# Row 0's attention moved ahead of the first experts, and the folds' chunks scaled by two engines

### Which function is being tuned?

```python
x = L0_attn_x
xn = _layernorm(x)
s = attn0(xn)              # 16 heads, pre/post mix of heads, top 8 of 16+512 scores, softmax
g = silu(ffn0(xn))         # gating softmax, 2 of 8 experts: silu(h1 * h3) @ W2 + b2, then @ Wf + bf
x = x + s * g
xn = _layernorm(x)
s = attn1(xn)              # one head, weights 128 x 128 over channels
g = silu(ffn1(xn))         # 2 of 8 experts with capacity: relu(x @ W1 + b1) @ W2 + b2
x = x + s * g
def attn0(x):
    q, k, v = heads(x @ Wq), heads(x @ Wk), heads(x @ Wv)
    k, v = concat(mem_k, k), concat(mem_v, v)
    dots = einsum('bhij,hk->bkij', q @ k.T * scale, pre_proj)      # causal mask, 8 largest kept
    attn = einsum('bhij,hk->bkij', softmax(dots), post_proj)
    return merge(attn @ v) @ Wo + bo
```

### What was edited?

The order of the work becomes: routing and folds, 24 of the 64 indirect stores, row 0's attention with the other 40 stores between its units (five per step of two heads), the first experts, then rows 1 to 7. Row 0's gathers, gate and sum are taken into row 1, beside row 1's own. Chunks of even folds are scaled by VectorE and those of odd folds by ScalarE (four activations each, into spare buffers); two folds begin before the routing is done. In row 0 the keys come from plain fp32 products (one matmul of mt_all and xnT in place of three of split halves); the splits of mt_all run in row 1. The experts' weights W1 and W3 are loaded after the folds, into buffers of their own, and are split by ScalarE and VectorE in row 0 (ScalarE and GpSimd before). The folds of W2, b2 and the biases come after row 0. The clearing of the second slots and the small loads come later as well, and x1_all is loaded row by row during the experts.

```diff
+        SCATTERS0 = B * PICKS
+        SCATTERS0_AHEAD = 24
+        SCATTER0_AT = (1, 2, 4, 5, 7)
...
+            sp.dma_start(bo_row[:, 0, :], row(bo)).then_inc(loaded_n, 16)
+            sp.wait_ge(consts, 1)
+            sp.dma_start(x0_slots.rearrange("(p r) c -> p (r c)", p=P).rearrange("p (k n) -> p k n", n=T),
+                         flat(sg).unsqueeze(1).to_broadcast([P, SLOTS0 * C // P // T, T])).then_inc(slots0_cleared, 16)
+
+            sp.wait_ge(chunk_read, FOLDS * HC)
+            sp.wait_ge(su_pe, R_COPIED)
+            for a, half in enumerate((h1, hu, ht, hh)):
+                for i, w in enumerate((W1, W3)):
+                    sp.dma_start(half[:, :, i * HID0:(i + 1) * HID0], w[2 * a:2 * a + 2].rearrange("e p n -> p e n")
+                                 ).then_inc(raw_in[a], 16)
+            sp.wait_ge(xnT_ps.sem, xnT_ps.at(0, 1))
+            sp.dma_start(flat(xn), xn_all[:, 1, :]).then_inc(xn_loaded.sem, 16)
+            small = [(wf, Wf), (b2T, b2), (bf_b[:, :], row(bf).partition_broadcast(P)), (qkv_raw, qkv_w), (projT[:, :], proj_w),
...
-            sp.dma_start(x_slots.rearrange("(p r) c -> p (r c)", p=P).rearrange("p (k n) -> p k n", n=T),
-                         flat(sg).unsqueeze(1).to_broadcast([P, SLOTS * C // P // T, T])).then_inc(slots_cleared, 16)
...
+            def scatter0(i):
+                r, n = divmod(i, PICKS)
+                pool.indirect_dma_start(
+                    out=x0_slots, out_offset=bass.IndirectOffsetOnAxis(ap=take0[:, r, n:n + 1], axis=0),
+                    in_=xn_all[:, r, (n % NT) * C:(n % NT + 1) * C], in_offset=None).then_inc(scattered0, 16)
...
+            ROOT_AT = {1: (2, 5)}
+            ROOT1_AT = {1: (4, 1)}
+            PICKS_AT = {1: ((6, 3), (6, 4), (6, 5), (6, 6), (6, 7))}
+            SCATTERS_AT = {1: tuple((7, u) for u in range(UNITS))}
+            PUT0_AT = {1: (2, 0)}
+            GATHERS0_AT = {1: ((2, 1), (2, 3), (2, 6), (3, 3), (3, 6), (4, 1), (4, 3), (4, 6))}
...
+                tail, last = b > 0, b == B - 1
                 routing = picks(b) if tail else None
+                gathers_at = GATHERS0_AT.get(b, tuple((it, u) for it in (1, 2, 3, 4) for u in (3, 6)))
+                scatters_at = SCATTERS_AT.get(b, SCATTER_AT)
                 for it in range(NIT):
                     for u in range(UNITS):
-                        if it or u or tail:
+                        if it or u or b > 1:
                             norm(it, u - 1)
-                        if not tail and it + 1 < NIT and u in (2, 5):
+                        if b == 0 and u in SCATTER0_AT:
+                            scatter0(SCATTERS0_AHEAD + len(SCATTER0_AT) * it + SCATTER0_AT.index(u))
+                        if b == 1 and it + 1 < NIT and u in (2, 5):
                             split_m(it + 1, int(u == 5))
+                        if b == 1 and 1 <= it * UNITS + u <= PICKS:
+                            gather0(it * UNITS + u - 1)
...
+            for i in range(SCATTERS0_AHEAD):
+                scatter0(i)
+            pool.wait_ge(g_split, 1)
+            next_g(0, 0)
+            row(0)
+            normalise(1, 0, -1)
...
+            pool.wait_ge(up0_ps, DUOS0)
+            split_m(0, 0)
+            split_m(0, 1)
+            next_g(0, 0)
+            take_puts(0)
+            for half in range(2):
+                pool.wait_ge(y0_stored[half], 16 * (GROUPS0 // 2))
+            pool.wait_ge(slots_cleared, 16)
+            for b in range(1, B):
+                row(b)
...
+            def evict(f):
+
+                act.wait_ge(chunk_read, HC * (f + 1))
+                dst, scale, at = (mt_all, float(DH) ** -0.5, 2 * f) if f < 4 else (n_all, 1.0, 2 * (f - 4))
+                act.activation(dst[:, at:at + 2, :, :].rearrange("p a k c -> p (a k c)"), bank(f % 2), ACT.Copy, scale=scale
+                               ).then_inc(fold_copied, 1)
+
+            def scale_chunk(f, c):
+
+                src, col, k = (wqT, pre_col, 4 * f) if f < 4 else (wo_sb, post_col, 4 * (f - 4))
+                if f >= 3:
+                    act.wait_ge(chunk_read, HC * (f - 2) + c + 1)
+                for j in range(4):
+                    ins = act.activation(spare[c][:, j * C:(j + 1) * C], src[:, c, :], ACT.Copy, scale=col[:, c, k + j:k + j + 1])
+                ins.then_inc(chunk_ready[1], 1)
...
+            evict(0)
+            for c in range(HC):
+                scale_chunk(3, c)
+            evict(1)
+            evict(2)
+            copied(mem_qk, bank(4)[:, 0:2 * C], 1)
+            for c in range(HC):
+                scale_chunk(5, c)
+            evict(3)
+            copied(g_hl[:, :, :, 0, :], bank(3)[:, 0:H * NM].rearrange("p (a k m) -> p a k m", a=NIT, k=2), G_COPIED)
+            evict(4)
+            for c in range(HC):
+                scale_chunk(7, c)
+            evict(5)
+            copied(r_all[:, :, :].rearrange("p a c -> p (a c)"), mb[:, 0:2 * C], R_COPIED)
+            evict(6)
+
+            def high13(e):
+                act.wait_ge(raw_in[e // 2], 32)
+                act.activation(w13_hl[:, e, 0, :], raw13[e], ACT.Copy).then_inc(w13_high, 1)
...
+            def scale_chunks(f):
+
+                src, col, k = (wqT, pre_col, 4 * f) if f < 4 else (wo_sb, post_col, 4 * (f - 4))
+                for c in range(HC):
+                    if f:
+                        dve.wait_ge(chunk_read, HC * (f - 2) + c + 1)
+                    dve.tensor_tensor(scaled[:, c, :, :], src[:, c, :].unsqueeze(1).to_broadcast([P, 4, C]),
+                                      col[:, c, k:k + 4].unsqueeze(2).to_broadcast([P, 4, C]), ALU.mult
+                                      ).then_inc(chunk_ready[0], 1)
+
+            dve.wait_ge(loaded_m, 16 * N_M)
+            scale_chunks(0)
...
+            scale_chunks(4)
+            dve.wait_ge(su_act, G_COPIED)
+            dve.tensor_tensor(g_hl[:, :, :, 1, :], bank(3)[:, 0:H * NM].rearrange("p (a k m) -> p a k m", a=NIT, k=2),
+                              g_hl[:, :, :, 0, :], ALU.subtract).then_inc(g_split, 1)
+            scale_chunks(6)
+
+            def low13(e):
+                dve.wait_ge(w13_high, e + 1)
+                dve.tensor_tensor(w13_hl[:, e, 1, :], raw13[e], w13_hl[:, e, 0, :], ALU.subtract).then_inc(w13_split, 1)
...
+            def fold(f, chunks=range(HC)):
+
+                if f >= 2 and 0 in chunks:
+                    pe.wait_ge(fold_copied, f - 1)
+                for c in chunks:
+                    pe.wait_ge(chunk_ready[f % 2], HC * (f // 2) + c + 1)
+                    rhs = spare[c] if f % 2 else scaled[:, c, :, :].rearrange("p k n -> p (k n)")
+                    pe.matmul(bank(f % 2), (wkT, wvT)[f // 4][:, c, :], rhs, start=(c == 0), stop=(c == HC - 1),
+                              skip_group_check=True).then_inc(chunk_read, 1)
...
+            def keys(b, it, k, guard):
+                if b == 0:
+                    return misc(b, it, f"keys{k}", guard, [(0, T, mt_all[:, it, k, :], xnT[:, :], True, True)])
+                if b == 1:
                     pe.wait_ge(mt_split, 2 * it + k + 1)
...
+            pe.wait_ge(xn0T_ready, B)
+            x_turned(0, None)
+            fold(7)
+            pe.wait_ge(fold_copied, FOLDS)
+            pe.wait_ge(routed0, 1)
+            pe.wait_ge(su_act, R_COPIED)
+            pe.wait_ge(su_done, 1)
+            row(0)
+            turned(1, -2, -3)
+            attend(1, -3, -4)
+            pe.wait_ge(loaded_s, 16 * N_S)
+            pe.wait_ge(*misc_left(0, NIT - 1, "values1"))
+            w2_fold(0, mb[:, :])
+            turned(1, -1, -2)
+            attend(1, -2, -3)
+            w2_fold(1, bank(2))
+            turned(1, 0, -1)
+            attend(1, -1, -2)
+            w2_fold(2, bank(3))
+            attend(1, 0, -1)
+            mem_turned(0, 1, (attnT_ready.sem, attnT_ready.at(1, 0)))
+            w2_fold(3, bank(4))
+            b2_fold(0, bank(0))
+            mem_attend(0, 1).then_inc(s0_ready.sem, 1)
+            turned0(0)
+            b2_fold(1, bank(1))
+            pe.wait_ge(sa_read.sem, sa_read.at(0, 1))
+            biases_fold(sa)
+            pe.wait_ge(su_act, SU_COPIES)
+            pe.wait_ge(w13_split, E0)
+            for d in range(DUOS0 + 3):
+                if d < DUOS0:
+                    up0(d)
+                if d % 2 == 0 and d // 2 + 1 < GROUPS0:
+                    turned0(d // 2 + 1)
+                if 2 <= d < DUOS0 + 2:
+                    hh_turned0(d - 2)
+                if d >= 3:
+                    down0(d - 3)
+
             pe.wait_ge(y0_copied, GROUPS0)
             pe.wait_ge(hh0T_ready, DUOS0)
-            x_turned(0, None)
-            row(0, False)
-            for b in range(1, B - 1):
-                row(b, True)
-            row(B - 1, True, last=True)
+            x_turned(1, None)
+            for b in range(1, B):
+                row(b)
```

(164 more changed lines are left out.)

254 lines of the change are left out of this document (87 added, 167 removed).

### Where does the old version spend its time?

One profiled execution on the slowest core, in us unless ns is written; L12 is line 12 of the kernel. 1 busy time (PEld: TensorE's weight loads), 2 busy tenths in 40 slices (PEclk: granted clock), 3 DMA queues, 4 the chain that ended last, 5 costly groups with the idle time before them and its releaser, 6 DMA issues.

```text
span 1576.1 us, 32996 instructions
## 1 busy us (share of the span) xinstructions
PE 1390.4 (88%) x10065; PEld 1201.1 (76%) x10065; DVE 1124.4 (71%) x3665; ACT 775.9 (49%) x1609; POOL 907.7 (58%) x1778
## 2 busy tenths in 40 slices
PE   5197499789999999999999999999999999989964
PEld 4144377579888888988988898898888888878843
DVE  5673377457878868877886887887788687754765
ACT  1101144346666656655665666566566565532321
POOL 3387477636535565574565557466455676723552
PEclk9999799879999999999999999999999999999987
DMA  8414123240000000000000000000000000012221
GB/s 243 155 41 148 57 68 82 67 130 10 5 8 15 9 16 13 10 10 17 10 7 14 15 8 17 11 10 11 9 18 5 10 23 9 10 34 73 75 77 38
DMA packets 67196, 62.53 MB, mean 40 GB/s; under 512 B 10840, under 2 KB 53955, under 8 KB 67026
## 3 DMA queue, kind: packets, MB, share of 16 engines
q1 hardware_dynamic: 58834, 45.22, 9.4%
q0 software_dynamic: 8192, 15.23, 3.3%
HBM read 32.88 MB, written 25.17 MB: 37 GB/s over the span
## 4 chain that ended last, share of the span: by engine, by line
PE 58%; DVE 13%; POOL 12%; issue 8%; ACT 3%; DMA 2%; POOLq 2%; DVEq 1%; SPq 0%; ACTq 0%
PE sa L1806 14%; PE sc L1784 11%; PE mb L1813 10%; PE tr L1795 7%; POOL x_slots L683 5%; DVE kept L1353 3%; DVE top L1343 2%; PE mb L1974 2%; POOL attn L810 2%; PE sc L1786 2%; PE tr L1642 1%; PE sc L1962 1%; POOL x_slots L785 1%; PE sa L1847 1%; PE sa L1993 1%
## 5 line engine op out<-in xcount | busy, mean ns | idle before, releaser
L810 POOL TENSOR_SCALAR attn<-kept,rden 128x128 f32<-128x128 f32 (+3 forms) x512 | 287.9, 562 | 404.4 <-DVE rden L1357 305.2
L1806 PE MATMUL sa<-wv,attnT 128*128 128x128 f32 x2560 | 382.0, 280 | 11.1 <-ACT wv L979 10.3
L1343 DVE MAX8 top<-sc 128x8 f32<-128x144 f32 (+3 forms) x512 | 263.3, 514 | 175.1 <-PE sc L1786 172.3
L1784 PE MATMUL sc<-k_hl,x_hl 128*128 128x272 f32 (+3 forms) x1920 | 366.0, 310 | 1.5 <-issue 1.5
L1806 PEld LDWEIGHTS sa<-wv,attnT 128*128 128x128 f32 x2560 | 326.4, 192 | 39.6 <-ACT wv L979 39.1
L1003 ACT ACTIVATE attnT<-tr 128x128 f32<-128x128 f32 (+3 forms) x512 | 224.1, 438 | 268.1 <-PE tr L1795 257.0
L997 ACT ACTIVATE ex<-sc,nmax 128x144 f32<-128x144 f32 (+3 forms) x512 | 277.1, 541 | 88.7 <-DVE nmax L1345 81.2
L1784 PEld LDWEIGHTS sc<-k_hl,x_hl 128*128 128x128 f32 x1920 | 282.8, 191 | 14.1 <-issue 2.2
L1353 DVE SCALAR_TENSOR_TENSOR kept<-sc,top,ex 128x144 f32<-128x144 f32 (+3 forms) x512 | 289.4, 565 | 2.0 <-issue 1.1
L1795 PE MATMUL tr<-ident,attn 128*128 128x128 f32 x1280 | 228.8, 277 | 26.8 <-POOL attn L810 24.2
L1795 PEld LDWEIGHTS tr<-ident,attn 128*128 128x128 f32 x1280 | 139.5, 142 | 35.5 <-POOL attn L810 32.1
(11 more groups left out here) (315 smaller groups left out, 1969.5 us busy)
## 6 DMA issues: line engine op xcount, KB each, us to landing
x_slots<-sg SPq DMA_DIRECT2D x1, 4608.0 KB, 17.4
y_pick<-x_slots SPq DMA_DIRECT2D x18, 256.0 KB, 3.1
y_slots<-wv SPq DMA_DIRECT2D x18, 256.0 KB, 2.4
x_slots<-sg SPq DMA_DIRECT2D x1, 2560.0 KB, 23.1
attn<-L_ffn_W SPq DMA_DIRECT2D x16, 128.0 KB, 3.8
fb<-L_ffn_b SPq DMA_DIRECT2D x2, 1024.0 KB, 7.0
xn_xn<-arena SPq DMA_DIRECT2D x8, 256.0 KB, 2.3
fb<-L_ffn_W SPq DMA_DIRECT2D x8, 256.0 KB, 5.4
```

What stands on the lines that cost most here:

```text
L810: pool.tensor_scalar(dst, src[:, NM:NM + P * (t + 1)], rden[:, t:t + 1], 1.0, ALU.mult, ALU.mult).then_inc(attn_ready.sem, 1)
L1343: dve.max(top8[:, t, :], src).then_inc(top_done.sem, 1)
L1784: pe.matmul(dst[:, lo:hi], x_hl[:, a, t * P:(t + 1) * P], k_hl[:, m, k, lo:hi], start=(i == 0), stop=(i == 2 and hi < w), skip_group_check ...
L1806: ins = pe.matmul(sa[:, t * C:(t + 1) * C], src[:, j * P:(j + 1) * P], wv[:, j, k, :], start=False, stop=False, skip_group_check=True)
```

### How fast was the old version?

| what | value |
|---|---|
| median of 3 runs | 1574.07 us (1573.54 to 1575.67) |
| profiled execution, its own time | 1577.86 us |
| its span in the trace | 1576.1 us |
| mean granted TensorE clock | 0.967 |

### What did the forecast say?

GpSimd's 64 indirect stores were taken to bound the front, with TensorE idle. An earlier row 0, less its stretch, drain, second fill and fuller row 1, brings row 1's steady state from 448 to 407: 41 us saved, 1533 us, range 1517 to 1554.

### What happened to the run time?

The edit saved 3.4% of the run time.

The changed kernel takes 1522.12 us (median of 4 runs, 1518.9 to 1525.78), beside 1574.44 us for the kernel before: a ratio of 0.9664, with a 95% interval of 0.965 to 0.9677. The forecast was 1533 us, with a range from 1517 to 1554.

A forecast was written before the change was run, and what follows sets the result against it.

The forecast's parts named there:

- That GpSimd bounded the front and TensorE idled: After the routing: GpSimd's 64 indirect stores, 74.2 us busy plus 25.1 of gaps, set the pace; TensorE idles 26.27 us.
- Row 0 at 110 us: Front: row 0 starts at 110 us instead of 313.7, after routing to 72, then 24 stores and five folds.
- The routing 4 us earlier: Routing: ends some 4 us earlier, at 72; second Exp loses its 7.12 us wait, chunks of two folds are added.
- Folds and stores last about as long, from the routing's end: Between routing and row 0: 24 stores take 36 us, five remaining folds at 7 us about as long.
- Row 0 stretched by 8 us through GpSimd's 40 stores: Row 0: takes some 8 us more, as 40 stores (52 us) keep GpSimd over 80% busy and sometimes late.
- The way to the experts, 6 us, and the experts, 137 us: After row 0: a drain and w2 folds cost 6 us; experts start near 258 and take 137 us.
- A second fill and the fuller row 1, 4 and 3 us: Row 1: second pipeline fill costs 4 us, splits and 8 extra gathers some 3; steady state near 407 us.
- The sum: Whole kernel: row 1's steady state reached near 407 us instead of 448, 41 us saved; later rows and second experts unchanged.
- The rival: Front and row 0: ScalarE and GpSimd set the pace, row 0 starts at 145, stretches 25 us: 1582 us; slower overall 0.04.

The follow-up runs named there:

- the five other variants: Changed kernel with 64 stores ahead of row 0: 1559.38 us; folds behind routing: 1539.89; both: 1557.16; VectorE scaling every chunk: 1528.3; 16 stores ahead: 1519.78.

### Why was the prediction right, and where its terms were off?

**The main cause.** Most of the gain comes from taking 40 of the 64 indirect stores of the first experts' tokens off the path: they now run beside row 0's attention, which does not need them. With all 64 put back ahead of row 0, and everything else as changed, the kernel took 1559.4 us instead of 1522.1, that is some 37 of the 52 us; its first scores waited 41.21 us for GpSimd. The other part, some 15 us, is what remains of the gain in that kernel. There the routing ends at about 63.5 instead of 76.2 us, the 64 stores are busy 63.2 instead of 74.2 us, and the two rows take 16.6 us more; how much each smaller part of the change adds (the plain fp32 keys of row 0, the later loads and folds of W2) was not tried by a run of its own. TensorE's clock does not explain it: its mean was 0.967 in the kernel before and 0.967 in the one with all 64 stores put back, which is 15 us faster, and 0.978 in the changed kernel, where TensorE's long idle stretch is gone.

**That GpSimd bounded the front and TensorE idled: right.** TensorE was busy 70.86 us of 101 while the stores were issued. It is now busy 66.70 us of 67 in the folds, and about as long in all (1390.4 and 1395.9 us).

**Row 0 at 110 us: too late by 5 (105.4).** The forecast put the routing's end at 72 us and 36 us of folds and stores behind it. Both parts were off, in opposite directions: the routing ended at about 63.5, and from there to the end of the last fold it took 41 us, five folds of 6.9 us and 7 us of small products and transposes between them. What set the start was not the routing at all: TensorE worked through its folds without a pause from 37.9 to 104.7 us, while the stores were done at 95.5.

**The routing 4 us earlier: it was 12.7.** The forecast took one wait of 7.12 us off, VectorE's for the gate's second Exp, which stood behind a weight copy on ScalarE, and put some 3 us of scaled chunks against it. But the first Exp stood behind such copies too, and VectorE had waited 5.56 us for it; after the change both waits are 0.38 us. The fold's chunks cost little: in the kernel before VectorE was idle until the first logits at 29.28 us, and with the chunks of one fold in that hole it is back at 30.86, 1.6 us later. And the comparisons on VectorE had run beside GpSimd's subtraction of weight halves, which slowed both. The first Exp's wait, then the comparisons of the second half with GpSimd's subtractions, then the first store of the kernel before, in order of time:

```profile
35.85 0.29 DVE L1180 TENSOR_REDUCE red<-wv 128x16 f32<-128x128 f32 x1 [5.56 <-ACT wv L921]
...
53.26 2.54 POOL L667 TENSOR_TENSOR w_hl<-attn,w_hl 128x512 fp32r<-128x512 f32 x2 [14.30 <-ACT w_hl L916]
54.74 2.13 DVE L1188 TENSOR_TENSOR fb<-wv 128x1024 f32<-128x1024 f32 x1
56.80 1.21 DVE L1189 TENSOR_TENSOR fb<-wv 128x1024 f32<-128x1024 f32 x1
57.82 3.51 POOL L667 TENSOR_TENSOR w_hl<-attn,w_hl 128x512 fp32r<-128x512 f32 x2 [2.03 <-ACT w_hl L916]
58.08 2.13 DVE L1191 TENSOR_TENSOR fb<-fb,ties 128x1024 f32<-128x1024 f32 x1
60.29 2.13 DVE L1193 TENSOR_TENSOR fb<-fb 128x1024 f32<-128x1024 f32 x1
...
76.58 1.24 POOL L683 DMA_INDIRECT x_slots<-arena,take  x1 [5.88 <-DVE take L1257]
```

and the same comparisons after the change, with GpSimd idle:

```profile
42.90 1.23 DVE L1253 TENSOR_TENSOR fb<-wv 128x1024 f32<-128x1024 f32 x1
44.05 1.22 DVE L1254 TENSOR_TENSOR fb<-wv 128x1024 f32<-128x1024 f32 x1
45.34 1.23 DVE L1256 TENSOR_TENSOR fb<-fb,ties 128x1024 f32<-128x1024 f32 x1
46.64 1.23 DVE L1258 TENSOR_TENSOR fb<-fb 128x1024 f32<-128x1024 f32 x1
```

Three of the four took 2.13 us where 1.23 is enough. Moving the split of the weights behind the folds took the copies out of the way of both Exps and the subtractions out of the way of the comparisons.

**Folds and stores last about as long, from the routing's end: right in kind, and the folds are the longer.** The stores ended at 95.5 us, the folds at 104.7. With only 16 stores ahead of row 0 the time was 1519.8 us, within the spread of the change; with all folds behind the routing it was 1539.9 us. That TensorE, at 0.86 us a chunk, is the folds' pace was right too: with every chunk scaled by VectorE the kernel took 1528.3 us, 6 us more, and TensorE waited for a chunk only once for long, 4.40 us while VectorE was still at the routing.

**Row 0 stretched by 8 us through GpSimd's 40 stores: wrong.** From its first scores to its last product the row took 132.4 us with them, and 131.8 with all stores ahead of it. By TensorE's idle time in it, 1.7 us against 1.0, the stores cost about 1 us. The forecast had GpSimd over 80% busy in the row; it was busy 67% (94.78 us of 141). Two things were off. The 52 us for the stores counted the 0.3 us between two issues as work, where the 40 stores were busy 42.1 us. And the splits that the row loses, 12.0 us in the kernel before (7.3 and 4.7), were named but not taken off: with them off even the forecast's own figures give 74%. Above all, busy was taken for late. The idle time ahead of GpSimd's products was waiting for VectorE's reciprocal, and the stores filled it; even 48 stores, 103.21 us of work in 141, did not lengthen the row (131.7 us).

**The way to the experts, 6 us, and the experts, 137 us: right** (5.5 us from the row's last product, and 139.5 us with the step to row 1's keys, for which the forecast had 142).

**A second fill and the fuller row 1, 4 and 3 us: too small.** Row 1 took 155.6 us from its keys to its last product, which then lies in row 2. Before, row 0 took 141.0 us of this kind, beginning from an empty pipeline, and row 1, behind a running row, 132.7. So an empty start cost 8.3 us there, and the fuller row 14.7 us beyond it. (By the forecast's own mark, which starts row 1 while row 0 still drains, the two terms are 13 us instead of 7.) Neither is the row's work alone. The start of row 0 before fell into a low clock: 0.74 granted in its first 14 us, 0.91 in the next 40, and 1.00 throughout in row 1. Of the 8.3 us, 3.5 are more idle time of TensorE and the rest more busy time; the runs do not separate what a fill costs at full clock. And this execution of the changed kernel gave row 1 a clock of 0.94. In the five other variants, whose row 1 is the same program, it took 150.8 to 153.1 us at 0.95 to 0.97. In the last third the clock can be seen by itself: 64.4 us at 0.95 against 61.2 at 1.00 for the same products (in the kernel with 16 instead of 24 stores ahead of row 0), where row 1 before took 57.1 at 1.00; here lie its own routing and eight stores, behind 16 gathers. By the same subtraction the fuller row then costs 10 to 12 us rather than 14.7. What remains is waiting: TensorE stood 8.7 us for ScalarE's copies of the values and 4.9 us for GpSimd's products in this row, and 1.6 and 2.1 us in row 1 before. How this divides among the splits, the gathers and row 0's gate was not tried by a run.

**The sum.** The forecast saved 41 us; 52 were measured. By its own marks, row 0's keys came 4.6 us sooner than it said, the way from there to the experts took 140.6 us instead of 148 (7.4 less), the experts 2.5 us less, and row 1 with its fill 6 us more. That makes 49.5 us at the last product of row 1's attention (541.1 us after, 590.6 before), and 2.6 us of later rows, within what executions differ by, make the 52. So the time was right partly by luck: the stretch of row 0 that was not there and the sooner start were partly offset by a row 1 that costs 13 us by these marks where 7 were given.

**The rival** (row 0 starting at 145 us and stretched, 1582 us; by the forecast's own terms, 35 us later and 17 us more stretch, it would be 1585) supposed that ScalarE's four activations a chunk or GpSimd would be the pace. ScalarE's chunks took 1.2 us each beside 0.86 of TensorE, but ScalarE had them ready a fold ahead, as each engine scales only every other fold.

### What carries over to other kernels?

When a long run of issues on one engine releases a stage, look for a stage behind it that does not need them and run that beside the issues: the gain is the later stage's start, and the other engine's idle waits can take the issues almost free (about 1 us for 40 of them here). Two such lengths in parallel do not add: the early folds were worth 18 us once the stores were away, and nothing before that (1557.2 us without them, 1559.4 with them, all stores ahead). Cutting a pipelined stage in two costs its fill again, at most 8 us here and part of that by a lower clock, and what is crowded into the first part after the cut must be counted on its own: 10 us or more here, more than the fill.

### What did the runs show of the hardware?

VectorE's two-operand instruction on SBUF slows beside GpSimd's: 2.13 us beside a subtraction on GpSimd and 1.23 alone, for 128x1024 fp32. The Trainium skill, "SBUF — State Buffer", section "Who interferes with whom", says that a VectorE instruction with two SBUF inputs contends with a GpSimd instruction that reads SBUF; this case's trace agrees.

GpSimd's indirect stores slow as well beside VectorE's scaling of a chunk, from 0.96 to 1.41 us each, with 0.30 us between them in both cases. The kernel before, in order of time, first beside VectorE's chunks and then without them:

```profile
130.17 1.41 POOL L683 DMA_INDIRECT x_slots<-arena,take  x1 [0.30 <-issue]
130.91 0.69 DVE L1271 TENSOR_TENSOR fb<-arena,ht 128x512 f32<-128x512 f32 x1 [0.17 <-PE sc L1636]
...
134.86 0.96 POOL L683 DMA_INDIRECT x_slots<-arena,take  x1 [0.30 <-issue]
```

With ScalarE scaling half the folds the 24 stores ahead averaged 1025 ns; with VectorE scaling all, 1140 ns. The same section of the Trainium skill's page "SBUF — State Buffer" reports a probe in which `tensor_tensor` did not stall a DMA, and infers as the reason that it leaves free the write interface that descriptor generation needs. For these stores, which also take a table of offsets from SBUF, the measurement decides: they took 0.45 us longer beside such an instruction. That the table is what they wait for was not tested.
